# Early key tiles split one unit ahead, their low part on GpSimd; the first context parts, the warm transposes and the residuals of pair 0 moved

**Profiler page.** The page is one execution under the profiler, slowest core; times in us unless marked ns, Lnnn a source line. Parts: engine busy times, 40 slices in busy tenths (PEclk is TensorE's granted clock), DMA queues, the critical chain, the costliest instruction groups (busy, mean ns, idle before and its releaser), DMA issues.

```text
span 1243.3 us, 18560 instructions
## 1 busy us (share of the span) xinstructions
PE 1169.0 (94%) x6410; PEld 1009.8 (81%) x6410; DVE 837.2 (67%) x1876; ACT 470.1 (38%) x1113; POOL 328.0 (26%) x193
## 2 busy tenths in 40 slices
PE   8999989887878788999999999999999998999998
PEld 6778878776767677898888898888889886788886
DVE  4775686676767677666666666566666677677775
ACT  3652344333333333343434434334443433422221
POOL 3451313131313222231313323131331311122221
PEclk8999999989999998999999999999999998999999
DMA  8440122121212121120101111010111001222221
GB/s 295 138 144 19 34 62 71 39 67 38 76 38 67 38 67 41 35 69 21 51 21 51 34 58 51 21 51 21 51 52 40 25 26 51 102 92 78 85 101 67
DMA packets 27289, 77.37 MB, mean 62 GB/s; under 512 B 3952, under 2 KB 6000, under 8 KB 27136
## 3 DMA queue, kind: packets, MB, share of 16 engines
q1 hardware_dynamic: 27056, 77.01, 18.8%
q10 hardware_dynamic: 208, 0.04, 0.0%
HBM read 69.69 MB, written 7.34 MB: 62 GB/s over the span
## 4 chain that ended last, share of the span: by engine, by line
PE 80%; DVE 11%; ACT 4%; issue 3%; DMA 1%; POOL 0%; DVEq 0%; SPq 0%; ACTq 0%; POOLq 0%
PE psum L1210 22%; PE psum L1212 22%; PE psum L1211 22%; DVE R L781 5%; ACT R L549 3%; PE psum L1418 3%; PE psum L1419 3%; PE psum L1370 2%; PE psum L1371 2%; PE psum L1359 2%; PE psum L1227 1%; DVE stat L792 1%; DVE xT_lo L781 1%; DVE X L1045 1%; DVE RAW L1066 1%
## 5 line engine op out<-in xcount | busy, mean ns | idle before, releaser
L495 POOL TENSOR_TENSOR R<-RAW,R 128x1024 fp32r<-128x1024 f32 x64 | 154.2, 2411 | 417.3 <-ACT R L549 417.3
L549 ACT ACTIVATE R<-psum 128x512 fp32r<-128x512 f32 (+1 forms) x245 | 138.6, 597 | 331.4 <-PE psum L1212 312.1
L781 DVE TENSOR_TENSOR R<-psum,R 128x512 fp32r<-128x512 f32 (+1 forms) x245 | 162.1, 686 | 150.0 <-ACT R L549 149.8
L549 ACT ACTIVATE R<-RAW 128x1024 fp32r<-128x1024 f32 (+2 forms) x169 | 134.6, 812 | 189.4 <-DVE RAW L1027 88.9
L1210 PE MATMUL psum<-xT_hi,R 128*128 128x512 f32 x432 | 169.6, 393 | 2.5 <-DVE xT_lo L781 2.4
L1211 PE MATMUL psum<-xT_lo,R 128*128 128x512 f32 x432 | 169.1, 391 | 0.0
L1212 PE MATMUL psum<-xT_hi,R 128*128 128x512 f32 x432 | 168.9, 391 | 0.0
L1210 PE MATMUL psum<-R 128*128 128x512 f32 x384 | 155.4, 405 | 11.9 <-DVE X L1045 9.0
L719 ACT ACTIVATE RAW<-RAW,u_nmx 128x128 f32<-128x128 f32 x256 | 99.7, 391 | 139.4 <-DVE u_nmx L1070 139.4
L1211 PE MATMUL psum<-R 128*128 128x512 f32 x384 | 152.4, 397 | 0.0
L1212 PE MATMUL psum<-R 128*128 128x512 f32 x384 | 151.8, 395 | 0.0
(11 more groups left out here) (133 smaller groups left out, 2299.4 us busy)
## 6 DMA issues: line engine op xcount, KB each, us to landing
RAW<-in_weights SPq DMA_DIRECT2D x64, 512.0 KB, 4.2
RAW<-in_words SPq DMA_DIRECT2D x11, 773.0 KB, 4.4
RAW<-in_scales SPq DMA_DIRECT2D x11, 768.0 KB, 5.7
k_early<-kst SPq DMA_DIRECT2D x20, 256.0 KB, 2.3
kst<-k_early SPq DMA_DIRECT2D x20, 256.0 KB, 2.6
kraw<-in_weights SPq DMA_DIRECT2D x10, 256.0 KB, 4.3
RAW<-in_ctxT SPq DMA_DIRECT2D x4, 512.0 KB, 7.4
RAW<-in_ctx SPq DMA_DIRECT2D x1, 2048.0 KB, 16.3
```

The lines of the kernel that those rows point to most:

```text
L495: pool.tensor_tensor(w_lo[k], RAW1[:, k * BLK:(k + 1) * BLK], w_hi[k].bitcast(F32), ALU.subtract).then_inc(w_ready[k], 1)
L549: return act.activation(o, i, ACT.Copy, **k)
L781: return dve.tensor_tensor(o, a, b.bitcast(F32), ALU.subtract)
```

**Starting point.**

| what | before |
|---|---|
| time, median of 3 runs | 1241.86 us (1239.56 to 1243.3) |
| the profiled execution, its own time | 1245.41 us |
| its span | 1243.3 us |
| TensorE (PE) busy | 1169.0 us, 94% |
| VectorE (DVE) busy | 837.2 us, 67% |
| ScalarE (ACT) busy | 470.1 us, 38% |
| GpSimd (POOL) busy | 328.0 us, 26% |
| mean granted clock | 0.974 |
| granted clock by stretch: 206 to 257, 257 to 308, 308 to 359, 359 to 410 us | 0.91, 0.92, 0.93, 0.97 |
| granted clock, 252 to 258 us | 0.50 |
| 26 warm transposes (L1234), from 1.58 us | 4.93 us |
| first key products, starts: at 9.52, 9.95, 10.37 us; at 14.33, 14.57, 14.80 us | 0.43 apart; 0.23 apart |
| GpSimd, 128x512 addition of a bias (L517) | 1.30 us |

**Task.**

```python
x = x + tanh(g_xattn[0]) * cross_attention_0(ctx, ctx, layernorm(x))      # softmax over ctx rows
x = x + tanh(g_ffn[0])   * lora_experts(layernorm(x), A, B, Wq, keys)     # 64 experts, top 16
x = x + tanh(g_xattn[1]) * cross_attention_1(layernorm(x), ctx, mask, position_bias, ...)
x = x + tanh(g_ffn[1])   * gated_ffn(layernorm(x), w1, w2, w3)            # 4 bit weights
# cross_attention_1, 8 batches of 128 rows, width 512, 32 heads of 128:
h = rmsnorm(x); q = h @ w_q.T; k = ctx @ w_k.T; v = ctx @ w_v.T
p = softmax(where(mask, q @ k.T + position_bias, -inf)); out = x + (p @ v) @ w_out.T
```

**Modification.** Five things. The early key tile of a unit is copied (high part, ScalarE) right after the exponentials of the unit before, and its low part is subtracted by GpSimd instead of VectorE. The high parts of the context's second half are copied before the first layer norm's tiles, and the third part of the transposed context is loaded before x; ScalarE and VectorE take the routing keys after the four context parts, and TensorE after the third. The warm transposes at the start go from 26 to 54. In early units the first output addition comes before the maxima, as in the others. In the first unit of pair 0 all four residual additions come after the normalised probabilities.

```diff
@@ -56,7 +56,7 @@
          (LN2_T, 1), (SCORES_T, 0), (ROUTE, 1), (EXPERTS, 0), (SCORES_T, 1), (EXPERTS, 1), (GATED_T, 0),
          (GATED_T, 1), (MIX, 0), (MIX, 1), (LN3_T, 0), (LN3_T, 1)]
 
-WARM_START = 26
+WARM_START = 54
 HALF_STAGES = (ROUTE, SCORES_T)
 
 EARLY = 5
@@ -333,9 +333,9 @@
             ctxT_part(0)
             early_weights(1)
             ctxT_part(1)
+            ctxT_part(2)
             x_part(0)
             x_part(1)
-            ctxT_part(2)
             ctxT_part(3)
             x_part(2)
             sp.dma_start(rawC, ctx.rearrange("b p d -> p b d")).then_inc(ld_ctx, 16)
...
@@ -509,7 +508,12 @@
             pool.wait_ge(filled, grp(LN3_T, HB - 1) + 1)
             pool.sem_inc(bm_free, 2)
 
-            def pair(i, more):
+            def early_lo(i, u):
+                pool.wait_ge(k_hi_s, i * 4 + (u + 1))
+                pool.tensor_tensor(k_lo, kst[:, u % 2, :].rearrange("p (a b) -> p a b", a=HB), k_hi.bitcast(F32),
+                                   ALU.subtract).then_inc(k_lo_s, 1)
+
+            def pair(i, more, early=False, then_early=False):
                 pool.wait_ge(ld_bias, i * 16 + 16)
                 for u in range(4):
                     h, t = unit(u)
@@ -519,12 +523,22 @@
                                        ALU.add).then_inc(bm_ready, 1)
                     if u == 0:
                         weight_lo(QK1, i)
+                    if early and u >= 2:
+                        early_lo(i, u - 1)
                 weight_lo(WO, i)
+                if early:
+                    early_lo(i, 3)
                 if more:
                     weight_lo(QK0, i + 1)
+                    if then_early:
+                        early_lo(i + 1, 0)
                     weight_lo(WV, i + 1)
 
-            with pool.Fori(0, PAIRS - 1) as i:
+            pair(0, True, then_early=True)
+            with pool.Fori(1, EARLY) as i:
+                pair(i, True, early=True, then_early=True)
+            pair(EARLY, True, early=True)
+            with pool.Fori(EARLY + 1, PAIRS - 1) as i:
                 pair(i, True)
             pair(PAIRS - 1, False)
 
@@ -573,17 +587,23 @@
                     act.wait_ge(spilled[n % 2], 16 * (n // 2))
                 copy(kst[:, n % 2, :], PS[early_bank(n)]).then_inc(kst_ready, 1)
 
+            def ctx_hi(c):
+                act.wait_ge(ld_ctx, 16)
+                copy(c_hi[:, 2 * c:2 * c + 2, :], rawC[:, 2 * c:2 * c + 2, :]).then_inc(const_hi, 1)
+
             ctxT_hi(0)
             ctxT_hi(1)
             act.wait_ge(ld_small, 48)
             act.activation(gate[:], par[:], ACT.Tanh).then_inc(gates_ready, 1)
-            act.wait_ge(filled, 1)
-            copy(g_hi, PS[bank(0)][:, 0:DC * NE].rearrange("p (c e) -> p c e", c=DC)).then_inc(hi0, 1)
             ctxT_hi(2)
             ctxT_hi(3)
             normalise(1, 0)
+            act.wait_ge(filled, 1)
+            copy(g_hi, PS[bank(0)][:, 0:DC * NE].rearrange("p (c e) -> p c e", c=DC)).then_inc(hi0, 1)
             early_out(0)
             early_out(1)
+            for c in (2, 3):
+                ctx_hi(c)
             for b in range(HB):
                 hi_T(grp(LN1_T, b), b, xT_hi)
             early_out(2)
@@ -594,10 +614,6 @@
                 hi_T(grp(LN1_T, b), b, xT_hi)
             early_out(5)
 
-            def ctx_hi(c):
-                act.wait_ge(ld_ctx, 16)
-                copy(c_hi[:, 2 * c:2 * c + 2, :], rawC[:, 2 * c:2 * c + 2, :]).then_inc(const_hi, 1)
-
             def exps0(h):
                 for b in half(h):
                     act.wait_ge(max0, b + 1)
@@ -609,7 +625,7 @@
                     act.wait_ge(rsum_ready, b + 1)
                     copy(p_hi[:, b, :], e0[:, b, :], scale=rsum[:, b:b + 1]).then_inc(p_hi0, 1)
 
-            for c in (2, 3, 0, 1):
+            for c in (0, 1):
                 ctx_hi(c)
             exps0(0)
             probs0(0)
@@ -673,7 +689,11 @@
                 copy(at_hi[:, h, HALF * t:HALF * t + HALF].rearrange("p (a b) -> p a b", a=HB), summed
                      ).then_inc(at_hi_s, 1)
 
-            def pair(i, first=False, last=False, early=False):
+            def early_hi(i, u):
+                act.wait_ge(ld_k[u % 2], (i - 1) * 32 + 16 * (u // 2 + 1))
+                copy(k_hi, kst[:, u % 2, :].rearrange("p (a b) -> p a b", a=HB)).then_inc(k_hi_s, 1)
+
+            def pair(i, first=False, last=False, early=False, then_early=False):
                 def value(k):
                     act.wait_ge(fill_done, fills(i, k, first))
                     n = k if k < 2 else k - 4
@@ -693,10 +713,7 @@
                         weight_hi(WO, i)
                     elif u == 3 and not last:
                         weight_hi(QK0, i + 1)
-                    if early:
-                        act.wait_ge(ld_k[u % 2], (i - 1) * 32 + 16 * (u // 2 + 1))
-                        copy(k_hi, kst[:, u % 2, :].rearrange("p (a b) -> p a b", a=HB)).then_inc(k_hi_s, 1)
-                    else:
+                    if not early:
                         act.wait_ge(k_done, k_count(i) + (u + 1))
                         copy(k_hi, PS[1].rearrange("p (a b) -> p a b", a=HB)).then_inc(k_hi_s, 1)
                     if first and u == 0:
@@ -721,6 +738,10 @@
                     exped.then_inc(exp_s, 1)
                     if first and u == 1:
                         early_out(EARLY_LAST + 1)
+                    if early and u < 3:
+                        early_hi(i, u + 1)
+                    if u == 3 and then_early:
+                        early_hi(i + 1, 0)
                     if early:
                         attended(i, u, asum)
                     if u == 3 and last:
@@ -730,9 +751,10 @@
                     if u in V_FILLS:
                         value(V_FILLS[u][1])
 
-            pair(0, first=True)
-            with act.Fori(1, EARLY + 1) as i:
-                pair(i, early=True)
+            pair(0, first=True, then_early=True)
+            with act.Fori(1, EARLY) as i:
+                pair(i, early=True, then_early=True)
+            pair(EARLY, early=True)
             with act.Fori(EARLY + 1, PAIRS - 1) as i:
                 pair(i)
             pair(PAIRS - 1, last=True)
@@ -818,13 +840,13 @@
 
             ctxT_lo(0)
             ctxT_lo(1)
+            ctxT_lo(2)
+            input_stats(0)
+            ctxT_lo(3)
+            norm_shift(1, 0)
             dve.wait_ge(hi0, 1)
             his[0] = 1
             sub(g_lo, PS[bank(0)][:, 0:DC * NE].rearrange("p (c e) -> p c e", c=DC), g_hi).then_inc(drained, 1)
-            input_stats(0)
-            ctxT_lo(2)
-            norm_shift(1, 0)
-            ctxT_lo(3)
             input_stats(1)
             for b in half(0):
                 if b == 2:
@@ -1094,9 +1116,9 @@
                         nibbles(0)
                     if u == 3 and last:
                         scaled(0, W_PARTS[0], fd0)
-                    dve.wait_ge(k_hi_s, i * 4 + (u + 1))
-                    k_from = kst[:, u % 2, :] if early else PS[1]
-                    sub(k_lo, k_from.rearrange("p (a b) -> p a b", a=HB), k_hi).then_inc(k_lo_s, 1)
+                    if not early:
+                        dve.wait_ge(k_hi_s, i * 4 + (u + 1))
+                        sub(k_lo, PS[1].rearrange("p (a b) -> p a b", a=HB), k_hi).then_inc(k_lo_s, 1)
                     if first and u == 1:
                         for b in (4, 5):
                             lo_T(grp(LN3_T, b), b, xT_hi, xT_lo)
@@ -1106,17 +1128,11 @@
                         for b in (6, 7):
                             lo_T(grp(LN3_T, b), b, xT_hi, xT_lo)
                     outs = [] if first and u == 1 else list(O_FILLS.get(u, []))
-                    for k in () if early else outs[0:1]:
+                    for k in outs[0:1]:
                         add_out(i, k, first)
                     maxima(u)
                     if early:
                         attended_sum(i, u, asum, av)
-                        for k in outs[0:1]:
-                            add_out(i, k, first)
-                    if first and u == 0:
-                        dve.wait_ge(xn_ready, 3 * B)
-                        attention_residual(4)
-                        attention_residual(5)
                     for k in outs[1:2]:
                         add_out(i, k, first)
                     if u == 3 and last:
@@ -1131,8 +1147,9 @@
                     if u in V_FILLS:
                         value(V_FILLS[u][1])
                     if first and u == 0:
-                        attention_residual(6)
-                        attention_residual(7)
+                        dve.wait_ge(xn_ready, 3 * B)
+                        for b in half(1):
+                            attention_residual(b)
                         settle()
                         dve.wait_ge(rms_ready, 2)
                         for b in half(1):
@@ -1271,7 +1288,7 @@
             for c in range(DC):
                 for n in range(EARLY_FIRST):
```

(2 more changed lines are left out.)

**Estimate beforehand.** The prediction took TensorE to bound the kernel, 1169.0 of 1243.3 us busy. Its terms: 1242 - 38 (score waits) - 6 (clock) - 2 (additions) - 2 (start) - 1 (pair 0) + 5 (given back) = 1198 us, range 1186 to 1214.

**After the run.** Faster: a run takes 5.4% less time than it did.

| what | before | after |
|---|---|---|
| time, median | 1242.58 us (1239.56 to 1244.9, 4 runs) | 1175.03 us (1174.35 to 1176.58, 4 runs) |
| profiled execution: its own time, its span | 1245.41, 1243.3 us | 1174.98, 1172.8 us |
| TensorE busy | 1169.0 us, 94% | 1142.3 us, 97% |
| VectorE / ScalarE / GpSimd busy | 837.2 / 470.1 / 328.0 us | 797.8 / 469.4 / 357.2 us |
| mean granted clock | 0.974 | 0.993 |

The ratio is 0.9459, with a 95% interval from 0.9436 to 0.9483: the kernel is 5.4% faster, 67.5 us by the medians, 70.5 us by the two spans. TensorE does the same products and 28 transposes more, and yet it is busy 26.7 us less; that is the first sign that more than waiting has gone.

The account below looks back on a forecast made before the run.

Parts of the forecast that it names:

- Which wait, and that it would go: Early units, pairs 1 to 5: scores' 41.2 us wait is for VectorE's low-part split of the key tile; 38 us go.
- the rival: Early units: GpSimd's splits queue behind its weight splits, scores wait about 2.5 us each; with start costs 1255 us; slower: 0.02.
- The clock: Four 51 us stretches from 206 us on: granted clock falls after the waits; without pauses an estimated 6 us come back.
- The order of the output additions: Early units: first output addition ahead of the maxima takes 2 us off the 9.0 us of waits for X.
- What is given back: Pair heads: value weights converted later, PE may wait about 1 us each; GpSimd's 20 operations collide with VectorE: 5 us together.
- The start and pair 0: Start: later first product, but closer products and no 2.10 us context wait, net 2 us gained; pair 0's later residuals: 1 us.
- GpSimd for the low part: Early key tiles: low part made about 12 us ahead on GpSimd, idle most of that time; no separate size.

**Why the prediction was wrong.**

The direction and the main mechanism were right; 1198 us was 23 us too high, and 1175 lies below the range of 1186 to 1214. The main cause of the 67.5 us: in the 20 early units TensorE stood still before the scores until VectorE's split of the early key tile was done, 41.2 us in all (2.7 us in 14 of them). Split a unit ahead, the tile is never waited for; with that part of the change alone the kernel took 1184.7 us beside 1242.71. Of the 65.0 us that pairs 1 to 5 became shorter, 41.6 are idle time (49.4 to 7.8 us) and 23.4 are TensorE's busy time (237.7 to 214.3 us). An estimated 18.9 of these fell because the granted clock rose from 0.93 to 1.00.

- **Which wait, and that it would go: right.** The prediction named VectorE's split of the key tile, not the query's, as the last to end, and counted 38 of 41 us. All 41.2 went, and the query's low part never took their place. Nor did the rival come that GpSimd's splits queue behind its weight splits and hold up the scores: no score product of the early pairs waits in the kernel after.
- **The clock: the step that failed.** The prediction counted "an estimated 6 us" for a clock that no longer falls behind the pauses; the measured term is about 19 us. It had the numbers for more: a granted clock of 0.50 right behind a pause, and 0.91, 0.92, 0.93 and 0.97 over four stretches of 51 us, which alone are 14 us short of the full clock. Over the whole of the early pairs, which end at 488 us and not at 461, it is 0.07 of 287 us, 20 us. That the pauses cause the low clock is shown. With the kernel before left whole and 16 transposes that nobody needs put in each long pause, the clock was 1.00 and the time 1225.42 us, 17.3 us less; without those transposes' 28.6 us TensorE was busy 218.8 us in the early pairs instead of 237.7, from which the 18.9 us are worked out. With all of the change but the keys the clock was 0.89 in the profiled execution, in spite of the 54 warm transposes.
- **The order of the output additions: too small.** 2 us were counted for TensorE's waits for X, the tile that VectorE adds the output products to. Putting the addition behind the maxima again in the kernel after cost 7.0 us. The wait itself was sized about right: 8.0 us of waits for X came back, but 5.5 us of waits for the value weights went, so TensorE's idle time in the early pairs grew by 2.7 us only. The other 5.0 us are busy time, in part a stretch of low clock (0.58 between 205 and 209 us); the rest was not taken apart. In the profiled execution of the change without the keys, 7 us less idle time than before stood beside 7.3 us more busy time.
- **What is given back: the sum near enough, the reason in part.** 5 us were counted for more work ahead of the value weights and for collisions; the wait for them at the heads of the pairs grew from 1.1 to 7.8 us, 6.7 us. GpSimd works on the key tile (1.73 us, where the prediction took 1.3) until 0.3 us after the value weights' high part is ready, and then takes 2.82 us for their low part where 2.39 us were seen before. But that is not all of it: with the low part back on VectorE, still a unit ahead, 4.5 us of this wait stay, and with the addition behind the maxima only 2.3 us show, since TensorE then waits for X instead. So 3.3 of the 6.7 us go with GpSimd's work on the key tile, and the other 3.4 were uncovered by the earlier addition; that the number fits is partly luck.
- **The start and pair 0: right in sum.** 3 us were counted, 2.2 are measured at the last unit of pair 0. At the first unit it was 4.3 us (151.72 against 156.01); the rest was given back in pair 0, where the clock now falls to 0.50 between 164 and 167 us, behind a pause of 1.87 us.
- **GpSimd for the low part: not what helps.** The prediction took both halves of the keys' change as one. Ahead but still on VectorE the kernel before came to 1178.38 us, and the kernel after to 1172.16. VectorE has the time: it is busy 172.4 of 218.8 us in that last stretch, even less than the 174.1 us with the splits on GpSimd, because its splits from kraw take 13.1 us there and 33.6 us beside GpSimd's.

By terms, in the profiled executions: TensorE's busy time in the early pairs fell by 17.4 us more than was counted (23.4 less 6; 12.9 of it the clock by the estimate above, 4.5 for which nothing was counted), the idle time there by 6.6 us more (41.6, less the 38 and 2 counted, plus the 5 given back), the part behind pair 5 by 3.3 us, for which nothing was counted (TensorE is busy 738.8 us there instead of 742.6); the start and pair 0 gave 0.8 us less than the 3 counted. Together that is the 26.5 us between the forecast 44 and the 70.5 us of the spans.

**What to carry to other kernels.**

A short pause of TensorE that comes back in every unit has two prices: its length, and the slower products behind it. Read the second from TensorE's busy time and the granted clock over the whole stage, not from one window; here it was nearly half as much again (18.9 us beside 41.2). Where a wait can't be removed at once, transposes that nobody needs, put into it, show what the clock alone is worth. When the first wait of a stage goes, look again at the smaller ones, and judge them by the idle and busy time of the whole stage: here one wait (8.0 us) stood in front of another, so the waits view gave neither what its removal saves in idle time (2.7 us) nor what it saved in all (7.0 us). And when an operand has been in memory for a whole unit, take it ahead before asking which engine should do it.

**What was not expected of the hardware.**

Pauses of 2.7 us, in 14 of 20 units of 11 to 16 us, were enough for products at the lower of the two clocks again and again: the mean granted clock was 0.93 over 287 us with TensorE busy 83% of it. With the pauses cut to 1.0 us by added transposes it was 1.00. A single pause isn't a sure sign: in the kernel after, the one of 2.3 us at the head of pair 1 (it ends at 205 us) was followed by no low clock; in two of the experiments the same pause was, with a granted clock of 0.69 between 209 and 212 us with the keys alone, and of 0.58 between 205 and 209 us with the addition behind the maxima. What decides there stays open.

VectorE's subtraction of two tiles in SBUF took 0.68 us alone and 2.4 to 2.9 us beside a 2.4 us subtraction of GpSimd; GpSimd's own took 1.7 us for 128x512 beside VectorE's. The Trainium skill, page "GPSIMD Engine Reference", section "Key points", says that GpSimd shares its SBUF interfaces with VectorE and names instructions with two SBUF inputs; these rows agree. VectorE's subtractions from PSUM took 0.65 us each at 205.34 us in the kernel before, with GpSimd at work on SBUF tiles at the same time.
